# Expanding the per-block scales of an FP4 quantizer on GpSimd

## What was changed

`emit_ladder` gets a flag `expand`, on by default. With it, GpSimd writes the inverse scales and the scales out to full width as f16 tiles (`ivx`, `sdx`), one value per column, and VectorE's two multiplies by a scale read these dense f16 tiles. The weight quantizer of the first stage keeps the old form (`expand=False`). The two ladders of the second stage, which had five scratch tiles each (`lbx`, `lbh`), now share five and the two new ones.

```diff
-        ah, b1, b2, b3, b4 = bufs
+        if expand:
+            ah, b1, b2, b3, b4, ivx, sdx = bufs
+        else:
+            ah, b1, b2, b3, b4 = bufs
...
         if part in (None, 1):
-            p.op("vector", lambda v: v.tensor_tensor(
-                a3(ah), src_ap3, bc(inv6_ap), ALU.mult),
-                reads=[src_key, inv6_key], writes=[ah.name])
+            if expand:
+                p.op("gpsimd", lambda g: g.tensor_copy(a3(ivx), bc(inv6_ap)),
+                     reads=[inv6_key], writes=[ivx.name])
+                p.op("gpsimd", lambda g: g.tensor_copy(a3(sdx), bc(sdeq_ap)),
+                     reads=[sdeq_key], writes=[sdx.name])
+                p.op("vector", lambda v: v.tensor_tensor(
+                    a2(ah), src2_ap, a2(ivx), ALU.mult),
+                    reads=[src_key, ivx.name], writes=[ah.name])
...
-        p.op("vector", lambda v: v.tensor_tensor(
-            a3(b2), a3(b2), bc(sdeq_ap), ALU.mult),
-            reads=[b2.name, sdeq_key], writes=[b2.name])
+        if expand:
+            p.op("vector", lambda v: v.tensor_tensor(
+                a2(b2), a2(b2), a2(sdx), ALU.mult),
+                reads=[b2.name, sdx.name], writes=[b2.name])
...
-    lbx = [SB2(f"lbx_{i}", [128, D], F16) for i in range(5)]
+    exb = [SB2(f"exb_{i}", [128, D], F16) for i in range(2)]
...
-    lbh = [SB2(f"lbh_{i}", [128, 1024], F16) for i in range(5)]
+    lbh = [SB2(f"lbh_{i}", [128, 1024], F16) for i in range(5)] + exb
+    lbx = lbh
```

More of the change, by code:

```diff
@@ L355, in emit_ladder @@
     def emit_ladder(src_ap3, src_key, w_, nb16, src2_ap, sdeq_ap, sdeq_key,
-                    inv6_ap, inv6_key, out_ap3, out_key, bufs, part=None):
-        ah, b1, b2, b3, b4 = bufs
+                    inv6_ap, inv6_key, out_ap3, out_key, bufs, part=None,
+                    expand=True):
+        if expand:
+            ah, b1, b2, b3, b4, ivx, sdx = bufs
+        else:
+            ah, b1, b2, b3, b4 = bufs
         bc = lambda a: a.unsqueeze(2).broadcast_to((128, nb16, 16))
@@ L361, in emit_ladder @@
         if part in (None, 1):
-            p.op("vector", lambda v: v.tensor_tensor(
-                a3(ah), src_ap3, bc(inv6_ap), ALU.mult),
-                reads=[src_key, inv6_key], writes=[ah.name])
+            if expand:
[6 more added lines that the diff above has]
+                    reads=[src_key, ivx.name], writes=[ah.name])
+            else:
+                p.op("vector", lambda v: v.tensor_tensor(
+                    a3(ah), src_ap3, bc(inv6_ap), ALU.mult),
+                    reads=[src_key, inv6_key], writes=[ah.name])
             p.op("vector", lambda v: v.scalar_tensor_tensor(
@@ L414, in emit_ladder @@
             reads=[src_key], writes=[b2.name])
-        p.op("vector", lambda v: v.tensor_tensor(
-            a3(b2), a3(b2), bc(sdeq_ap), ALU.mult),
-            reads=[b2.name, sdeq_key], writes=[b2.name])
+        if expand:
+            p.op("vector", lambda v: v.tensor_tensor(
+                a2(b2), a2(b2), a2(sdx), ALU.mult),
+                reads=[b2.name, sdx.name], writes=[b2.name])
+        else:
+            p.op("vector", lambda v: v.tensor_tensor(
+                a3(b2), a3(b2), bc(sdeq_ap), ALU.mult),
+                reads=[b2.name, sdeq_key], writes=[b2.name])
         p.op("vector", lambda v: v.tensor_tensor(
@@ L450, in emit_bqjob @@
                 q16b[:, 0:wid].rearrange("p (b k) -> p b k", k=16), "q16b", lbq,
-                part=part)
+                part=part, expand=False)
             if part == 2:
@@ L483, in emit_bqjob @@
             q16b[:, 0:wid].rearrange("p (b k) -> p b k", k=16), "q16b", lbq,
-            part=(1 if part == 1 else None))
+            part=(1 if part == 1 else None), expand=False)
         if part == 1:
```

## The computation

```python
def fp4_quant_dequant(x):                    # along the last dim, blocks of 16
    xb = x.reshape(shape[:-1] + (shape[-1] // 16, 16))
    scale = jnp.max(jnp.abs(xb), axis=-1, keepdims=True) / 6.0
    scale = jnp.maximum(scale, jnp.float32(1e-12))
    xn = xb / scale
    idx = jnp.searchsorted(_MID, jnp.abs(xn))
    q = _GRID[idx] * jnp.sign(xn) * scale
    return q.reshape(shape)

x = x + attn(layernorm(x), Wq, Wk, Wv)       # x is 32 x 2048 x 1024, FFT-based attention
y = layernorm(x)
h = silu(fp4(y) @ fp4(w_gate).T) * (fp4(y) @ fp4(w_up).T)    # 2816 wide
x = x + fp4(h) @ fp4(w_down).T
```

## Baseline

| | |
|---|---|
| time, median of 2 runs | 8162.27 us (8142.6 to 8181.95) |
| the profiled execution | 8133.72 us, its span 8132.2 us |
| granted TensorE clock, mean by core | 0.725 to 0.727 |
| busy, whole span | PE 54%, DVE 67%, ACT 21%, POOL 5% |
| DVE busy from 3550 to 8132 us | 3461.08 of 4582 us |
| ACT busy there | 807.88 us |
| PE busy there | 2478.59 us |
| POOL busy there | 118.94 us |

### One profiled run, no edit

One profiled execution on the slowest core, in us unless ns is written; L12 is line 12 of the kernel. 1 busy time (PEld: TensorE's weight loads), 2 busy tenths in 40 slices (PEclk: granted clock), 3 DMA queues, 4 the chain that ended last, 5 costly groups with the idle time before them and its releaser, 6 DMA issues.

```text
span 8132.2 us, 63700 instructions; the slowest of 8 cores (8098.6 to 8132.2 us)
## 1 busy us (share of the span) xinstructions
PE 4355.1 (54%) x17096; PEld 1768.1 (22%) x17096; DVE 5476.4 (67%) x9640; ACT 1717.4 (21%) x2511; POOL 368.9 (5%) x464
## 2 busy tenths in 40 slices
PE   3455666566566650355555555555555555555555
PEld 1122222222222220122222222222222222222222
DVE  2466666666666662577777777777777777777777
ACT  0133233233323330111111111111111111111111
POOL 0000000000000000000000000000000000000000
PEclk8677777777777775677777777777777777777777
DMA  2111111111111113100000000000000000000000
GB/s 58 42 46 43 44 41 46 43 39 46 43 43 39 44 42 85 29 13 14 16 16 11 16 16 11 16 16 16 11 16 16 11 16 16 11 16 16 16 11 16
DMA packets 131791, 224.37 MB, mean 28 GB/s; under 512 B 76146, under 2 KB 77170, under 8 KB 131442
## 3 DMA queue, kind: packets, MB, share of 16 engines
q10 hardware_dynamic: 94578, 86.07, 3.7%
q1 hardware_dynamic: 18432, 67.12, 2.9%
q0 software_dynamic: 18432, 67.12, 2.0%
HBM read 118.56 MB, written 84.41 MB: 25 GB/s over the span
## 4 chain that ended last, share of the span: by engine, by line
DVE 52%; PE 16%; issue 11%; ACT 11%; DMA 7%; DVEq 2%; POOL 1%; ACTq 0%; POOLq 0%; SPq 0%
PE psa L769 4%; PE psa L950 4%; PE psa L958 3%; DMA x<-x 3%; DVE lbh L362 3%; DVE lbh L365 3%; DVE bmh L987 3%; DVE lbh L395 2%; DVE lbh L401 2%; DVE lbh L404 2%; DVE lbh L386 2%; DVE lbh L377 2%; ACT up L974 2%; DVEq L157 2%; DVE hbP L977 1%
## 5 line engine op out<-in xcount | busy, mean ns | idle before, releaser
L1025 PE MATMUL psa<-wdT,hqT 128*128 128x512 f16 x2816 | 894.0, 487 | 1137.2 <-ACT hqT L1018 1134.5
L950 PE MATMUL psa<-wgT,xqT 128*128 128x512 f16 (+1 forms) x3072 | 1155.8, 384 | 405.1 <-ACT xqT L932 405.1
L958 PE MATMUL psa<-wuT,xqT 128*128 128x512 f16 (+1 forms) x3072 | 1147.0, 382 | 0.0
L1013 PE MATMUL pst<-id,hqP 128*128 128x128 f16 x1408 | 346.6, 246 | 657.5 <-DVE hqP L418 476.1
L1025 PEld LDWEIGHTS psa<-wdT,hqT 128*128 128x128 f16 x2816 | 321.2, 119 | 1648.9 <-issue 1508.9
L412 ACT ACTIVATE lbh<-hbP 128x1024 f16<-128x1024 f16 (+1 forms) x192 | 189.2, 985 | 2049.9 <-DVE lbh L404 2049.9
L977 DVE TENSOR_TENSOR hbP<-sil,up 128x512 f16<-128x512 f16 (+1 forms) x384 | 142.3, 398 | 574.4 <-ACT up L974 574.4
L950 PEld LDWEIGHTS psa<-wgT,xqT 128*128 128x128 f16 x3072 | 314.9, 103 | 761.0 <-issue 488.7
L549 PE MATMUL psa<-g_k,xlnT 128*128 128x512 f16 x1024 | 383.2, 463 | 115.4 <-ACT uu L611 112.6
L531 PE MATMUL pst<-id,xln 128*128 128x128 f16 x512 | 134.9, 263 | 507.3 <-DVE xln L520 440.4
L769 PE MATMUL psa<-a,wT 128*128 128x512 f16 x1024 | 362.5, 531 | 79.9 <-ACT wT L765 79.9
(11 more groups left out here) (159 smaller groups left out, 7573.0 us busy)
## 6 DMA issues: line engine op xcount, KB each, us to landing
x<-x SPq DMA_DIRECT2D x64, 512.0 KB, 4.3
x2spill<-x POOLq DMA_DIRECT2D x64, 512.0 KB, 5.0
x<-x2spill SPq DMA_DIRECT2D x64, 512.0 KB, 3.3
out<-x POOLq DMA_DIRECT2D x64, 512.0 KB, 3.0
qraw<-wg ACTq DMA_DIRECT2D x22, 512.0 KB, 3.6
qraw<-wu ACTq DMA_DIRECT2D x22, 512.0 KB, 3.6
qraw<-wd ACTq DMA_DIRECT2D x16, 512.0 KB, 3.6
wgq<-q16b ACTq DMA_DIRECT2D x22, 256.0 KB, 4.2
```

The lines of the kernel that those rows point to most:

```text
L950: t_.matmul(PSA[pj][:, 0:wj], xqT[rr][:, kk * 128:(kk + 1) * 128], WgT[:, kk * DFF + joff: kk * DFF + joff + wj], start=(kk == 0), stop=(k ...
L958: t_.matmul(PSA[pj][:, 512:512 + wj], xqT[rr][:, kk * 128:(kk + 1) * 128], WuT[:, kk * DFF + joff: kk * DFF + joff + wj], start=(kk == 0), ...
L1013: p.op("tensor", lambda t_, kk=kk, m2=m2: t_.transpose(PST[:, kk * 128:(kk + 1) * 128], hqP[m2][:, kk * 128:(kk + 1) * 128], id16[:]), rea ...
L1025: t_.matmul(PSA[2][:, hh * 512:(hh + 1) * 512], hqT[r][:, gk * 128:(gk + 1) * 128], WdT[:, gk * D + hh * 512: gk * D + (hh + 1) * 512], st ...
```

## On the chip

New time over old: 1.0413, so slower.

| | before | after |
|---|---|---|
| time, median | 8147.4 us (10 runs) | 8534.87 us (11 runs, 8490.52 to 8572.35) |
| ratio | | 1.0413, 95% interval 1.0355 to 1.0471: slower |
| cores 0 and 2 in the profiled execution | 8099.8 and 8132.2 us | 8375.8 and 8372.3 us |
| cores 6 and 7 in the profiled execution | 8098.6 and 8117.5 us | 8474.5 and 8489.0 us |
| granted TensorE clock, cores 0 to 3; 4 to 7 | 0.726; 0.725 | 0.716 to 0.717; 0.695 to 0.701 |

In every execution of the changed kernel the cores of at least one die (cores 0 to 3 or 4 to 7) ran at a lower granted clock than the others and ended later; the median is that of all executions, the ratio counts those in which this cost least, and the change itself is read from the second stage alone, on cores whose clock was not lowered there.

The account below looks back on a forecast made before the run. VectorE was taken to bound the second stage. Savings of 222 us against waits gave net +100 us, or +390 us with a port collision, held likelier; the forecast was 8,510 us, range 8,250 to 8,850, slower by over 2% at 0.80.

Parts of the forecast that it names:

- What bounds the kernel: Second stage: VectorE sets the pace, with 52% of the span; time added to it inside a ladder reaches the end nearly in full.
- What the change saves: VectorE's two multiplies by a block scale: 0.53 us less each at 1024 columns, 0.40 at 768; 3.5 us a tile, 222 us.
- The wait: Before VectorE's first multiply: GpSimd's expansion of the inverse, 1.2 us plus 0.1 to 0.2 us handoff; 5.1 us a tile.
- The collision: VectorE's first multiply also waits for GpSimd's second expansion through a shared port; waits become 9.6 us a tile, held likelier.
- the branch held likelier: Second stage, multiply waits for both expansions: 9.6 us of waits, net +6 us a tile, +390 us.
- that without (+100 us): Second stage, bare waits for the inverse's expansion only: 5.1 us a tile, net +1.6 us a tile, +100 us.
- The other side: GpSimd expansions of some 0.6 us without a collision: 2.8 us a tile lost against 3.5 gained; time 8,115 us.

## Afterwards

### Why the prediction was right, and where its terms were off

**The main cause.** VectorE, on the path, waited for GpSimd to expand the inverse scales: 314.6 us idle before the first multiply over 64 tiles on a core whose clock was not lowered, against 28.0 before. On top, the second expansion ran into that multiply and lengthened it by 172.9 us. Against these 459.5 us stand 221.8 us of shorter multiplies, and the wait for TensorE grew by 38.5 us: +275.8 us in all, and the second stage was 276.1 us longer. That these are the causes was shown by taking each away. With the inverse alone expanded the collision was gone (0.693 us in place of 1.42 for the same multiply) and the wait was not: the second stage took 215.1 us more than before. With both expanded and the scales first, the collision with this multiply was gone too, and the wait was not: +126.2 us. With the scales alone expanded there was neither: -52.1 us.

**What bounds the kernel (right).** The prediction held that what is added to VectorE inside a ladder (the quantizer's sequence of instructions) reaches the end nearly in full. That VectorE's own differences, 275.8 us, add up to the stage's growth, 276.1 us, is no test of it, since an engine's busy and idle times always fill the stage. The test is whether another wait shrank to make room, and none did: VectorE's wait for the sign from ScalarE went from 113.2 to 112.8 us, that for the next x from 166.6 to 164.7, and that for TensorE grew from 574.5 to 613.0. This growth of 38.5 us, 0.6 us a tile, was not in the forecast.

**What the change saves (right in size, not all on the path).** Forecast were 3.5 us a tile, by 0.53 us for each long and 0.40 us for each short multiply, with no gain for the first multiply on x, whose source is f32. Measured were 93.8 + 128.0 = 221.8 us, 3.47 a tile; the multiply on x, without a collision, takes 1.225 us with the broadcast and with the dense tile. The dense multiplies take 0.692 us, the others 1.225. The Trainium skill, "VectorE: DVE Perf Modes", section "What auto-detection actually checks", says that the fast mode needs 16-bit elements in every tensor; the traces agree, by 0.692 us against 1.225 with one f32 operand. The forecast counted the short second multiply at its full 0.40 us; but TensorE's next work hangs on an earlier instruction of VectorE, and the 25.6 us of this multiply came back as a wait for TensorE.

**The wait (right, a little too long).** Forecast were 1.2 us for an expansion with 0.1 to 0.2 us of handoff, 5.1 us a tile, scaled from a GpSimd operation with two inputs at 2.37 us. Measured: an expansion of 1024 columns takes 1.04 us, the handoffs 0.24, so that VectorE stands idle for 1.28 us in place of 0.11, and a tile loses 286.6 / 64 = 4.5 us.

**The collision (right in kind, too large).** The prediction charged the multiply with the whole second expansion, 3.75 x 1.2 = 4.5 us a tile, if the two engines exclude each other, and held that likelier than not. They do. With both expansions made but read by nobody, the stage still grew by 320.5 us, and the two engines took turns: in the stretch looked at, whichever instruction came first kept its duration, and the later one was longer by most of the overlap. The Trainium skill, "SBUF — State Buffer", section "Who interferes with whom", has this as a lock held for the whole instruction; the trace agrees, with 2.10 us for an expansion of 1.04 that started 0.03 us after a multiply. But the charge was 172.9 / 64 = 2.7 us a tile: the second expansion had run for 0.16 us when the multiply started, and the multiply, held for 0.88 us, then needed 0.54 us where it takes 0.69 alone. So it lost 0.73 us, not 1.2: the expansion was shorter than estimated, had begun earlier, and a held instruction does not lose all of the overlap.

**The sum (near in part by luck).** Wait and collision were each forecast too large: by the branch held likelier the change costs 390 us, and on cores whose clock was not lowered it cost 276. The forecast time, 8,510 us, lies 348 us above the 8162.27 us measured first for the kernel before, between the branch with a collision and that without (+100 us), and the medians turned out 387 us apart (8147.4 and 8534.87). That they come so near is luck: the slowest core stood on a die at a lower granted clock in every execution. In the profiled one that core lost 90.7 us in the first stage, whose code the change doesn't touch, at a granted clock of 0.67 in place of 0.72, and 275.7 us in the second. Of the four cores whose clock was not lowered, the slowest took 8414.5 us, 282 more than the slowest core before: the kernel is slower by over 2% without the clock too, but without it the time would have come out about 100 us below the forecast. Why the clock was lower on one die each time was not shown.

**The other side (not met).** The prediction's way to a kernel about 45 us faster was an expansion of 0.6 us without a collision. The expansion took 1.04 us and collided.

### What to carry to other kernels

Before work is moved to another engine, see when its input is ready and when its result is needed. The expanded scales lay ready 10 us before their use (6121.95 and 6132.00 in the timeline of core 7) and cost no wait; the inverse was the very last thing before its use and cost 1.28 us each time, more than twice what the faster multiply gave (0.53 us).

In these runs a GpSimd copy that reads SBUF did not run beside VectorE's multiplies, its scalar_tensor_tensor or its tensor_scalar, so such a copy belongs beside an instruction like the reciprocal, which was not held up, or into VectorE's idle time.

A saving behind the point from which the next engine's path leaves VectorE was given back as a longer wait. Here that was argued from the order of the instructions (25.6 us), not taken away in a run of its own.

### What the runs showed of the hardware beyond that

- The lock also holds for a scalar_tensor_tensor of one f16 tile with itself (1.87 us in place of 1.225) and for a tensor_scalar (1.07 in place of 0.43), while a reciprocal of 64 columns kept its 0.55 us beside a running expansion.
- A held instruction doesn't lose the full overlap: 0.73 us of 0.88 for a multiply of VectorE behind an expansion, 1.06 us of 1.20 for an expansion behind a multiply.
- VectorE's saving can lengthen the next wait for TensorE. With the scales alone expanded that wait grew by 60.0 us; in the tiles looked at, TensorE had been idle for 6 to 7 us before its matmuls of 512 columns, and these stayed at the longer duration of 0.63 us until 6056.3, 5.1 us after the first one, against 3.4 us (6032.6 to 6036.0) before. The granted clock was 0.50 in both stretches (the 1.2 GHz level) and 1.00 behind them (2.4 GHz, 0.38 us a matmul). TensorE, before, core 2:

```profile
6036.01 0.61 PE L950 MATMUL psa<-wgT,xqT 128*128 128x512 f16 x1
6036.43 0.40 PE L958 MATMUL psa<-wuT,xqT 128*128 128x512 f16 x1
6036.67 0.38 PE L950 MATMUL psa<-wgT,xqT 128*128 128x512 f16 x1
```

The same with the scales alone expanded, core 2:

```profile
6056.28 0.64 PE L967 MATMUL psa<-wgT,xqT 128*128 128x512 f16 x1
6056.71 0.43 PE L975 MATMUL psa<-wuT,xqT 128*128 128x512 f16 x1
6056.98 0.38 PE L967 MATMUL psa<-wgT,xqT 128*128 128x512 f16 x1
```

Over the stage the mean of the gate matmuls rose from 406 to 416 ns, so more of them ran at the lower level there too. That this makes the remaining 34 us of that wait (60.0 less 25.6) is likely and was not isolated. With the inverse alone expanded, where no saving lies behind the path, the wait grew by 26.5 us as well, and those matmuls had a mean of 415 ns.
